# First-norm statistics on ScalarE one batch ahead, and a new order of work in heads 8 to 15 of a decoder layer

### Which function is being tuned?

```python
x = x + attn(layernorm(x))            # causal, 16 heads of 16; q and k get rope, then an RMS norm
x = x + xattn(layernorm(x), ctx)      # per batch: gelu(x @ ctx.T) * (x @ ctx.T) @ ctx, 1024 rows of ctx
x = x + ffn(layernorm(x))             # 8 experts, top 2 of sigmoid scores, plus a shared expert
# x: (8, 512, 256) float32, ctx: (8, 1024, 256) float32
...
def _layernorm(x, axis=-1, eps=1e-05):
    m = jnp.mean(x, axis=axis, keepdims=True)
    v = jnp.var(x, axis=axis, keepdims=True)
    return (x - m) / jnp.sqrt(v + eps)
```

### What does the change do?

The mean and the variance of the first norm come from two passes of ScalarE per tile, an identity and a square, both with a sum at the output, in place of VectorE's batch-norm instructions. They run one batch earlier, at the end of the cross-attention of batch b for batch b+2 (for batch 1, in heads 2 and 3 of batch 0), and the powers on POOL move there with them. `x` is therefore loaded apart from its transpose, and earlier; the batch before last is taken out of the loop. In heads 8 to 15 the rope steps on POOL, the rope roots on ScalarE, the third-norm transposes of tiles 2 and 3 on TensorE (now in PSUM bank 7) and the steps of VectorE around them get a new order.

```diff
...
+            def next_x(b):
+
+                sp.wait_ge(sq1_ready, at(b, NT, NT))
                 sp.sem_inc(passed, 1)
+                load_x(b + 1)
...
+                    if g == 2 and more:
+                        next_x(b + 1)
...
@@ VectorE
-            def norm1(b):
-
-                steps["front"] = 0
-                dve.wait_ge(x_loaded, at(b, 16, 16))
-                for i in range(NT):
-                    ins = nc.vector.bn_stats(stats1[:, i, :], x_in[:, i, :])
...
                 if before is not None:
                     norm3(before, 2)
+                    norm3(before, 3)
                 divide(b, 0)
-                if before is not None:
-                    norm3(before, 3)
                 if more:
-                    norm1(n)
                     rope_in(n, 0)
                     rope_in(n, 1)
                 take(b, 1)
                 divide(b, 1)
                 if more:
                     rope_in(n, 2)
-                    rope_inverse(n, 0)
-                    rope_norm(n, 0)
+                    for i in range(2):
+                        rope_inverse(n, i)
+                        rope_norm(n, i)
                 take(b, 2)
                 divide(b, 2)
                 if more:
-                    rope_inverse(n, 1)
-                    rope_norm(n, 1)
                     aug_low(n, 0)
                     rope_inverse(n, 2)
                     rope_norm(n, 2)
-                    aug_low(n, 1)
                 if before is not None:
                     router(before)
+                if more:
+                    rope_in(n, 3)
+                    aug_low(n, 1)
                 take(b, 3)
...
                 if more:
-                    rope_in(n, 3)
                     query_T(n, 1)
-                    aug_low(n, 2)
+                    rope_inverse(n, 3)
+                    rope_norm(n, 3)
                 for f in range(NF):
                     activate(b, f, act)
                     if more:
                         if f == 0:
-                            rope_inverse(n, 3)
-                            rope_norm(n, 3)
+                            aug_low(n, 2)
...
@@ ScalarE
+            def total1(b, i):
+                sc.wait_ge(x_loaded, at(b, 16, 16))
+                nc.scalar.activation(xn[:, i, :], x_in[:, i, :], ACT.Identity, accum_out=sum1[:, i:i + 1]).then_inc(sum1_ready, 1)
+
+            def spread1(b):
+                sc.wait_ge(mean1_ready, at(b, 1, 1))
+                for i in range(NT):
+                    nc.scalar.activation(xn[:, i, :], x_in[:, i, :], ACT.Square, bias=mean1[:, i:i + 1], scale=1.0 / 16,
+                                         accum_out=var1[:, 0, i:i + 1]).then_inc(sq1_ready, 1)
...
-                        if h in (12, 13):
-                            norm3_T(before, h - 10)
+                        if h in (13, 14):
+                            norm3_T(before, h - 11)
                     if more:
                         if h in (9, 10, 11):
                             qk_out(n, h - 9)
-                        if h == 13:
+                        if h == 12:
                             for i in range(3):
                                 rope_root(n, i)
-                        if h in (14, 15):
-                            aug_high(n, h - 14)
+                        if h == 13:
+                            aug_high(n, 0)
                 if more:
                     qk_out(n, 3)
+                    aug_high(n, 1)
+                    rope_root(n, 3)
                     v_out(n, 0, b)
...
                     key_T(n, 1)
-                    rope_root(n, 3)
                 for f in range(NF):
...
+                        if f >= 4 and stats:
+                            total1(b + 2, f - 4)
+                if stats:
+                    spread1(b + 2)
+                    sc.wait_ge(sq1_ready, at(b + 2, NT, NT))
                 total3(b, 0)
...
@@ POOL
+            def minus_mean1(b):
+                pool.wait_ge(sum1_ready, at(b, NT, NT))
...
                 for h in range(CUT, H):
                     causal(b, h)
+                    if more and h in (9, 11):
+                        rope_sin(n, (h - 9) // 2)
                     if before is not None:
                         if h == 8:
                             root3(before, 3)
-                        if h in (10, 11):
-                            xh_low(before, h - 8)
+                        if h in (9, 10):
+                            xh_low(before, h - 7)
                     if more:
-                        if h == 9:
-                            root1(n)
-                            rope_sin(n, 0)
-                        if h == 10:
-                            rope_add(n, 0)
-                        if h == 11:
-                            rope_sin(n, 1)
+                        if h in (10, 11, 13):
+                            rope_add(n, (10, 11, 13).index(h))
                         if h == 12:
-                            rope_add(n, 1)
                             rope_sin(n, 2)
-                        if h == 13:
-                            rope_add(n, 2)
...
+                if stats:
+                    minus_mean1(b + 2)
                 minus_mean3(b, 0)
                 root3(b, 0)
                 xh_low(b, 0)
+                if stats:
+                    root1(b + 2)
...
@@ TensorE
-                if i == 2 and now is not None:
-                    pe.wait_ge(y_taken, at(now, NG, 2))
+                if i == 2:
+                    if n is not None:
+                        pe.wait_ge(cos_ready, at(n, NT, 1))
...
-                    ins = nc.tensor.transpose(half(6)[:, k * P:(k + 1) * P], xh[:, i, k * P:(k + 1) * P], identh[:])
+                    ins = nc.tensor.transpose(half(6 + i // 2)[:, k * P:(k + 1) * P], xh[:, i, k * P:(k + 1) * P], identh[:])
...
-                    if before is not None and h in (12, 13):
-                        tr3(before, h - 10, b)
-                    if more:
-                        if h in (8, 9, 11, 15):
-                            i = (8, 9, 11, 15).index(h)
-                            qk(n, i, b, before)
-                        if h in (12, 13):
-                            v(n, h - 12, b)
-                    if h == 14:
-                        values(b, 2, before)
-                        if before is not None:
-                            gate(before, n if more else None)
+                    if more and h in (8, 9, 11):
+                        qk(n, (8, 9, 11).index(h), b, before)
+                    if before is not None and h in (12, 14):
+                        tr3(before, h // 2 - 4, b, n if more else None)
+                    if h == 13:
+                        if more:
+                            v(n, 0, b)
+                            v(n, 1, b)
+                        values(b, 2)
+                    if more and h == 14:
+                        qk(n, 3, b)
+                    if before is not None and h == 15:
+                        gate(before)
                 values(b, NG - 1)
...
```

More of the change, by code:

```diff
@@ L118, in decoder_kernel @@
         carve_x = carver(carve_k([P, NT * C * 2], F16))
-        stats1 = carve_x([P, NT, 6], F32)
-        mv1 = carve_x([P, NT, 2], F32)
+        sum1 = carve_x([P, NT], F32)
+        mean1 = carve_x([P, NT], F32)
         var1 = carve_x([P, 2, NT], F32)
@@ L276, in decoder_kernel @@
         divide_step = sem("divide_step")
+        sum1_ready = sem("sum1_ready")
+        mean1_ready = sem("mean1_ready")
+        sq1_ready = sem("sq1_ready")
         var1_ready = sem("var1_ready")
@@ L369, in load_x, with load_xT @@
                              ).then_inc(x_loaded, 16)
+            def load_xT(b):
                 sp.dma_start(xT[:].rearrange("p k t -> p (k t)"),
@@ L406, in store_xt, with next_xT @@
                              xT3[:].rearrange("p k t -> p (k t)")).then_inc(xh_stored, 16)
-            def load_next(b):
-                sp.wait_ge(rstd1_ready, at(b, 2, 2))
+            def next_x(b):
+                sp.wait_ge(sq1_ready, at(b, NT, NT))
                 sp.sem_inc(passed, 1)
+                load_x(b + 1)
+            def next_xT(b):
                 sp.wait_ge(qkv_done, at(b, NT, NT))
                 sp.sem_inc(passed, 1)
-                load_x(b + 1)
+                load_xT(b + 1)
             def batch(b, first, last, more):
@@ L423, in batch @@
                     if g == 0 and first:
-                        load_next(0)
+                        next_x(0)
+                        next_xT(0)
+                    if g == 2 and more:
+                        next_x(b + 1)
                     if g == 2 and last:
@@ L439, in batch @@
                 if more:
-                    load_next(b + 1)
+                    next_xT(b + 1)
                 if last:
@@ L446, in _ @@
             load_x(0)
+            load_xT(0)
             sp.dma_start(wqkv_in, A["wqkv"]).then_inc(first_in, 16)
@@ L548, in link @@
```

(81 more changed lines are left out.)

### Where does the old version spend its time?

The page is one execution under the profiler, slowest core; times in us unless marked ns, Lnnn a source line. Parts: engine busy times, 40 slices in busy tenths (PEclk is TensorE's granted clock), DMA queues, the critical chain, the costliest instruction groups (busy, mean ns, idle before and its releaser), DMA issues.

```text
span 1505.0 us, 32516 instructions
## 1 busy us (share of the span) xinstructions
PE 1312.2 (87%) x9538; PEld 888.5 (59%) x9539; DVE 959.3 (64%) x2514; ACT 700.8 (47%) x1307; POOL 695.3 (46%) x1231
## 2 busy tenths in 40 slices
PE   5688979889898897988977898896999999999993
PEld 2245545355454554544535565555888888888882
DVE  5868878688687786877832653434565565565551
ACT  3464765647556466564543565552332332322320
POOL 5161643615527146272433256763555555555551
PEclk9699999999999999999988999998999999999997
DMA  4000220301203003030132364552232232332234
GB/s 150 29 1 29 70 72 2 113 28 42 99 1 112 28 15 125 1 112 0 57 126 83 134 181 112 135 145 80 43 49 42 49 49 44 47 49 45 46 48 126
DMA packets 61778, 102.26 MB, mean 68 GB/s; under 512 B 7711, under 2 KB 51181, under 8 KB 59197
## 3 DMA queue, kind: packets, MB, share of 16 engines
q1 hardware_dynamic: 44685, 80.99, 17.0%
q0 software_dynamic: 17024, 20.53, 8.7%
HBM read 74.30 MB, written 31.60 MB: 70 GB/s over the span
## 4 chain that ended last, share of the span: by engine, by line
PE 56%; DVE 13%; POOL 10%; issue 8%; ACT 5%; DMA 4%; DVEq 0%; SPq 0%; ACTq 0%; POOLq 0%
PE ps L1884 14%; PE ps L1870 14%; PE ps L1638 6%; PE ps L1552 4%; PE ps L1627 4%; PE ps L1598 3%; POOL slot_dram L1425 3%; DVE ps L650 3%; DMA work_region<-in_wu 3%; PE ps L1580 2%; POOL weights_region L1343 2%; PE ps L1803 2%; PE ps L1788 2%; POOL weights_region L1322 2%; POOL weights_region L1432 1%
## 5 line engine op out<-in xcount | busy, mean ns | idle before, releaser
L1262 ACT ACTIVATE work_region<-ps,bup 128x256 f32<-128x256 f32 x312 | 131.1, 471 | 319.2 <-PE ps L1870 315.9
L650 DVE CUSTOM_DVE_ANT_0 ps<-ps,work_region 128x512 f32<-128x512 f32 (+3 forms) x512 | 234.8, 525 | 17.9 <-PE ps L1552 16.0
L1884 PE MATMUL ps<-weights_region,work_region 128*128 x1872 | 218.6, 273 | 5.6 <-issue 1.0
L1870 PE MATMUL ps<-work_region,weights_region 128*128 128x256 f16 x1872 | 212.3, 274 | 1.1 <-DVE work_region L991 1.1
L1343 POOL TENSOR_SCALAR_AFFINE_SELECT weights_region<-weights_region 128x128 f32<-128x128 f32 x512 | 148.5, 318 | 118.6 <-ACT weights_region L1085 115.6
L1085 ACT ACTIVATE weights_region<-ps 128x512 f32<-128x512 f32 (+1 forms) x256 | 167.2, 703 | 74.0 <-PE ps L1580 72.9
L1884 PEld LDWEIGHTS ps<-weights_region,work_region 128*128 128x128 f16 x1872 | 177.3, 98 | 38.0 <-issue 16.9
L1870 PEld LDWEIGHTS ps<-work_region,weights_region 128*128 x1872 | 183.9, 98 | 23.3 <-issue 1.4
L1471 POOL DMA_INDIRECT res_dram<-work_region,g_dest x78 | 134.8, 1728 | 81.2 <-DVE work_region L1013 63.4
L1552 PE MATMUL ps<-weights_region 128*128 128x512 f16 (+3 forms) x512 | 112.0, 312 | 19.8 <-DVE work_region L650 18.0
L1627 PE MATMUL ps<-work_region,weights_region 128*128 128x512 f32 x256 | 119.4, 607 | 4.1 <-ACT work_region L1091 4.1
(11 more groups left out here) (174 smaller groups left out, 2099.6 us busy)
## 6 DMA issues: line engine op xcount, KB each, us to landing
work_region<-in_x SPq DMA_DIRECT2D x16, 512.0 KB, 3.9
weights_region<-in_ctx SPq DMA_DIRECT2D x8, 1024.0 KB, 6.8
weights_region<-in_ctxT SPq DMA_DIRECT2D x8, 1024.0 KB, 9.0
work_region<-in_wu SPq DMA_DIRECT2D x8, 1024.0 KB, 7.4
work_region<-in_wd SPq DMA_DIRECT2D x8, 1024.0 KB
work_region<-in_xT SPq DMA_DIRECT2D x8, 512.0 KB, 4.4
x_dram<-work_region SPq DMA_DIRECT2D x8, 512.0 KB, 3.4
xh_dram<-work_region SPq DMA_DIRECT2D x8, 512.0 KB, 3.2
```

Of the source, the lines that this page charges most:

```text
L650: ins = nc.vector.tensor_tensor_reduce(ps[:, 3 + r, c:c + w], ps[:, 3 + r, c:c + w], mask[:, T - w:T], 1.0, -BIG, ALU.add, ALU.max, mx[:, ...
L1262: nc.scalar.activation(m_gelu[:, q % 2, f % 2, :], ps[:, q, (f % 2) * MB:(f % 2 + 1) * MB], ACT.Gelu, bias=bup[:, bass.ds(e, 1), f:f + 1]. ...
L1870: ins = nc.tensor.matmul(ps[:, f // 2, (f % 2) * MB:(f % 2 + 1) * MB], weights[:, 0, w, bass.ds(e, 1), c:c + P].rearrange("p o n -> p (o n)"),
L1884: ins = nc.tensor.matmul(ps[:, 4 + u, i * C:(i + 1) * C], a[:, f, i * P:(i + 1) * P], weights[:, 1, w, bass.ds(e, 1), f * C:(f + 1) * C].r ...
```

### How fast was the old version?

| | us |
|---|---|
| time, median of 3 runs | 1508.43 (1505.12 to 1512.28) |
| profiled execution, own time | 1506.7 |
| its span | 1505.0 |
| TensorE matmul busy | 1312.2 (87%) |
| VectorE busy | 959.3 (64%) |
| ScalarE busy | 700.8 (47%) |
| POOL busy | 695.3 (46%) |

### What was expected?

No engine is full in heads 8 to 15; a chain hopping between engines sets the time. About 3.5 us for each of six or seven batches, less 3, saves some 20 us: 1488 us, range 1468 to 1505.

### Did it help?

New time over old: 0.9966, so close to no change.

The kernel after takes 1501.66 us (median of 20 runs, 1496.51 to 1506.73) against 1507.28 us for the kernel before in the same comparison: a ratio of 0.9966, 95% interval 0.9952 to 0.9980. It is 0.34% faster, or 5.6 us, where 1488 us was forecast. The profiled execution took 1501.8 us, its span is 1499.8 us, and TensorE's granted clock has a mean of 0.945 (before 0.952).

A forecast was written before the change was run, and what follows sets the result against it.

The forecast's parts named there:

- Heads 8 to 15: Statistics and powers leave these heads, POOL's queue shortens about 2 us: 2 to 3 us of TensorE's 5.0 us idle per batch.
- The GELU stretch: Behind the heads, the last rope root moves ahead of the values' copies, its table load leaving the chain: 1.5 us.
- The sum: Whole kernel: about 3.5 us for each of six or seven batches, less 3 us once, some 20 us gained.
- The two terms: Per batch: 2 to 3 us of TensorE's idle time in heads 8 to 15, 1.5 us before the first GELU.
- What was added on ScalarE: Eight ScalarE passes per batch, about 0.4 us each, land in its waits and should be nearly free.
- The 3 us set aside for batch 0: Only batch 0 does the added ScalarE passes inside its heads: some 3 us, once.
- The stated way to the other side: Roots at head 12 hold ScalarE, exponentials slip: 2 us per batch lost, 1520 us; chance of slower 0.09.

### Why was the prediction wrong?

**The main cause.** The prediction was 1488 us; the kernel took 1501.66 beside 1507.28 us for the kernel before, a ratio of 0.9966 instead of about 0.987. The statistics' move was worth more than forecast: alone, in the old order, it gave 0.9827. The new order took some 21 us of it back, by two placements on POOL. The low halves of the third norm stand one head ahead of ScalarE's cast that feeds them, and the rope addition of tile 3 runs beside VectorE's last second-norm pass. With both moved and all else of the new order kept, the kernel took 1472.25 us beside 1505.84 for the kernel before, a ratio of 0.9778. Each placement leaves TensorE a longer wait, and behind the waits its granted clock was at half. In the kernel after, a batch lost behind the heads the 1.5 us that it had gained in them: 95.64 us, as before.

**Heads 8 to 15: right about POOL, wrong about what follows.** The forecast was that POOL's queue gets about 2 us shorter and that 2 to 3 us of TensorE's idle time go. Counted from the first take of the batch (VectorE's transpose of the first four heads' values), POOL's last select did end 2.0 us sooner (24.4 instead of 26.4 us), but the heads, up to the last take, went only from 30.60 to 29.06 us. TensorE's wait of 2.21 us before the late transpose went, but the one before the last values grew from 2.82 to 4.06 us. With the statistics alone the heads took 25.0 us in the best batches. I had read the move of the low halves in the diff as a gain, without asking whether ScalarE's cast moves too; it does not, and POOL waited 1.29 us for it in mid-queue. Put back by one head, that alone cut TensorE's wait before the last values from 4.06 to 2.43 us and the kernel's ratio to 0.9878.

**The GELU stretch: the step that failed outright.** The forecast was 1.5 us a batch, by taking a table load off the chain. The first GELU came 15.24 us after the last take before and 15.40 us after it now, and the GELU loop behind it went from 15.8 to 17.2 us. The load did leave; but the rope addition that the new order freed to run earlier fell on VectorE's pass, which then took 1.35 instead of 0.41 us, so the hidden matmuls began later, and they ran in 5.39 instead of 3.69 us. The term was also too large by itself. With both POOL operations moved, in a batch at full clock, the first GELU comes after 13.7 us, but the loop then takes 16.9 us, with TensorE busy in 16.08 of them: of the 1.5 us 0.4 are left. The Trainium skill bears on the collision, in "SBUF — State Buffer", section "SBUF: two separate sides": GpSimd and some VectorE instructions take a shared pair of ports in turn, each for a whole instruction. The trace agrees with such a wait: VectorE's pass, started 0.06 us after POOL's addition, ended at 498.89 us, 0.16 us after it. That it was the ports, no run shows; with the addition moved away the pass took 0.41 us again.

**The clock: not in the sum at all.** I counted waits at their length. In the heads the last values took 4.49 us in the kernel after and 2.36 us in batches whose clock was full; the hidden matmuls took 5.39 and 3.69 us. Against full clock these two cost 3.8 us a batch, more than the 2.5 us by which the two waits are longer than with both POOL operations moved (4.06 and 1.69 against 2.44 and 0.76 us). The kernel before already paid the first of the two, with 4.03 us for its last values. Two batches of one run, with the same 3.3 us wait, took 26.6 us in the heads at a granted clock of 1.00 and 28.8 us at 0.90. Extra matmuls in the wait before the last values held the clock at 1.00 and the values at 2.36 us, with POOL as late as ever. The Trainium skill says in "TensorE: Matmul & The Clock Gate", section "HAM oscillation — how this bites in real kernels", that waits for data between groups of matmuls can bring TensorE back to half clock. The trace agrees for the 4.06 us wait. But a kernel with the statistics and only POOL's new order kept full clock over a 3.81 us wait in four of six batches, and with both POOL operations moved the clock fell behind waits of 2.4 us in five of six. So the length of a wait does not decide it here, and what does was not found.

**The sum.** The two terms, 2 to 3 us in the heads and 1.5 us behind them, add to 3.5 to 4.5 us a batch, and the sum took the lower end. The first was worth 1.5 us in the traced batch, and the second came out as a loss of 1.5 us.

**What was added on ScalarE: right.** The eight passes cost nothing: with the statistics alone the GELU loop took 15.8 us, as before. The 3 us set aside for batch 0 did not show: its first values are taken at 80.0 us, before at 80.2.

**The stated way to the other side** was that the rope roots at head 12 hold back the exponentials. It did not happen: ScalarE's last exponential ended 20.8 us after the first take, 3.5 us before POOL's last select.

### What carries over to other kernels?

When an operation is moved ahead on one in-order engine, look at once where its producer stands on the other engine: an early place is only a longer wait, and everything queued behind it pays. When an operation is freed from a wait, ask what it will now run beside, above all on VectorE and GpSimd. Price a wait of TensorE twice: its length, and the matmuls behind it at half clock; read the granted clock of each stretch before the sum, not after it. And before a stretch's gain goes into the sum, ask what sets the end of the stretch behind it: a GELU that starts 1.5 us earlier gained 0.4 us, with TensorE busy nearly all through the loop.

### What did the runs show of the hardware that was not expected?

Three kernels with different waits had the same batch. One batch took 95.64 us in the kernel before, 95.64 us in the kernel after, and 95.56 us with the rope addition moved, though there TensorE's second wait was 0.93 us shorter than in the kernel after and the hidden matmuls were back at 3.70 us. What the chain gave up came back as half clock elsewhere in the batch: by the granted clock TensorE stood at half for 6.8 us of it before, 10.2 us after, and 10.2 us with the rope addition moved. Batches at full clock got out of it: 90.0 us with the statistics alone, 89.9 us with both POOL operations moved. Why the three agree so closely was not settled.
